# Splitting the spread of v into four transfers, and loading the x tile two slots later into two buffers

## What was changed

The one transfer per half of VB that carried both 64-row blocks of v (a pattern of three dimensions) becomes two plain ones of 64 rows by 64 columns, so four issues a tile in place of two; TensorE waits for 64 on the semaphore in place of 32. The load of x moves from lag 5 to lag 7 and from ahead of the store and the spread of v to behind them, and its ring shrinks from four buffers to two.

```diff
--- before.py
+++ after.py
@@ -145,7 +145,7 @@
 
 
     tab, tab64, tab32, Pm, mT, wc, PT, xt, r = columns(
-        later.free_rows, 512 + TABLES["table"], TABLES["table64"], TABLES["table32"], 2 * H * D, 4 * P, 4 * P, 4 * P, 4 * P,
+        later.free_rows, 512 + TABLES["table"], TABLES["table64"], TABLES["table32"], 2 * H * D, 4 * P, 4 * P, 4 * P, 2 * P,
         2 * P)
     tab64, tab32 = tab64[0:D, :], tab32[0:32, :]
     qk, ta = columns(later.keys, 40 * D, 9 * 32)
@@ -153,7 +153,7 @@
     sq, xTt = columns(later.shifted, 18 * (D + 1), 4 * P)
     Pm = Pm.rearrange("p (b h d) -> p b h d", b=2, h=H)
     mT, wc, PT = (v.rearrange("p (c n) -> p c n", c=4) for v in (mT, wc, PT))
-    xt, r = xt.rearrange("p (b n) -> p b n", b=4), r.rearrange("p (b n) -> p b n", b=2)
+    xt, r = (v.rearrange("p (b n) -> p b n", b=2) for v in (xt, r))
     xTt = xTt.rearrange("p (b n) -> p b n", b=4)
     qk = qk.rearrange("p (b h d) -> p b h d", b=4, h=10)
     sq = sq.rearrange("p (b h d) -> p b h d", b=2, h=9)
@@ -211,8 +211,8 @@
     loaded, factors_in = sem("loaded"), sem("factors_in")
     made = sem("made")
     prods, weights_kept = sem("prods"), sem("weights_kept")
-    stored = [sem(f"stored{i}") for i in range(2)]
-    x_in, xT_in, v_spread, v_kept = ([sem(f"{k}{i}") for i in range(4)] for k in ("x_in", "xT_in", "v_spread", "v_kept"))
+    x_in, stored = ([sem(f"{k}{i}") for i in range(2)] for k in ("x_in", "stored"))
+    xT_in, v_spread, v_kept = ([sem(f"{k}{i}") for i in range(4)] for k in ("xT_in", "v_spread", "v_kept"))
     sined, scores_kept, gate_args = sem("sined"), sem("scores_kept"), sem("gate_args")
     projected, kqv_copied, squared = sem("projected"), sem("kqv_copied"), sem("squared")
     roped, mean_sq, inv_rms, k_normed = sem("roped"), sem("mean_sq"), sem("inv_rms"), sem("k_normed")
@@ -250,10 +250,6 @@
             a = Tile(at, 0)
             if a.t + 2 < tiles:
                 load(a.t + 2)
-            f = Tile(at, 5)
-            if f.live:
-                f.free(sp, y_added, 4)
-                sp.dma_start(xt[:, f.u4, :], x[bass.ds(f.t * P, P), :]).then_inc(f.ring(x_in), 16)
             n = a.t - 18
             if a.live and 0 <= n < len(later.loads):
                 if n == 0:
@@ -276,10 +272,14 @@
             if e.live:
                 e.wait_ring(sp, v_kept, 16)
                 e.free(sp, summed, 4)
-                for h in range(2):
-                    sp.dma_start(VB[D * h:D * h + D, e.u4, :, D * h:D * h + D],
-                                 v_dram[e.t * P:e.t * P + P, :].rearrange("(q k) d -> k q d", q=2)
-                                 ).then_inc(e.ring(v_spread), 16)
+                for q in range(2):
+                    for h in range(2):
+                        sp.dma_start(VB[D * h:D * h + D, e.u4, q, D * h:D * h + D],
+                                     v_dram[bass.ds(e.t * P + D * q, D), :]).then_inc(e.ring(v_spread), 16)
+            f = Tile(at, 7)
+            if f.live:
+                f.free(sp, y_added, 2)
+                sp.dma_start(xt[:, f.u2, :], x[bass.ds(f.t * P, P), :]).then_inc(f.ring(x_in), 16)
             g = Tile(at, 10)
             if g.live:
                 g.wait(sp, x1_done)
@@ -361,7 +361,7 @@
                 if h.t == 0:
                     pe.wait_ge(weights_kept, 2)
                 h.wait(pe, PT_copied)
-                h.wait_ring(pe, v_spread, 32)
+                h.wait_ring(pe, v_spread, 64)
                 h.free(pe, mT_copied, 1)
                 for q in range(2):
                     last = nc.tensor.matmul(
@@ -520,7 +520,7 @@
                 k.wait(dve, y_done)
                 k.wait_ring(dve, x_in, 16)
                 k.free(dve, x1_done, 2)
-                V.tensor_tensor(r[:, k.u2, :], ps_y, xt[:, k.u4, :], ALU.add).then_inc(y_added, 1)
+                V.tensor_tensor(r[:, k.u2, :], ps_y, xt[:, k.u2, :], ALU.add).then_inc(y_added, 1)
             if b.live:
                 b.wait(dve, squared)
                 b.free(dve, inv_rms, 2)
```

## The computation

```python
q = rmsnorm(rope((h @ w_qc @ w_qup)))          # 8 heads of 64
k = rmsnorm(rope(h @ w_k)); v = h @ w_v        # one k and one v of 64 for all heads
mixed = g0 * comp_out + g1 * sel_out + g2 * sw_out   # each one: probabilities @ v (or block means of v)
y = einsum(mixed, w_out_group) @ w_out
x = layernorm(x + y)
```

## The kernel as it stood

| what | value |
|---|---|
| median of three runs | 597.24 us |
| the profiled execution | 597.24 us, span 595.4 us |
| mean granted TensorE clock | 0.954 |
| busy: PE, DVE, ACT, POOL | 84%, 81%, 73%, 73% |
| DMA queue q1 (all of SP's transfers) | 66230 packets, 27.8% of 16 engines |
| self-attention's adds of x (L523) | 32, from 47.5 us to 224.0 us |

### Profiler output for the unedited kernel

How to read it: one execution, slowest core, us unless ns; L and a number is a source line. 1 busy time by engine, 2 the same in 40 slices (tenths; PEclk the granted TensorE clock), 3 DMA queues, 4 the chain that set the end, 5 groups by cost and what they waited for, 6 DMA issues and landing times.

```text
span 595.4 us, 17434 instructions
## 1 busy us (share of the span) xinstructions
PE 500.4 (84%) x5258; PEld 391.4 (66%) x5258; DVE 479.7 (81%) x1710; ACT 433.8 (73%) x1290; POOL 437.4 (73%) x446
## 2 busy tenths in 40 slices
PE   6758888888888786999999999853888979999861
PEld 3446666666666573677777777652878879888720
DVE  2678999999999877488899889984888768999612
ACT  3689999999999864688898777531566656768704
POOL 6678989898989676157666798888777777788722
PEclk9889999999999898899999999985899999999987
DMA  2155565664462221111111111113332332723152
GB/s 70 38 214 218 210 253 206 258 183 135 132 212 55 72 56 52 38 37 42 42 41 42 42 42 43 43 51 87 82 78 79 80 83 75 216 78 90 53 177 70
DMA packets 71503, 60.69 MB, mean 102 GB/s; under 512 B 21592, under 2 KB 64758, under 8 KB 69110
## 3 DMA queue, kind: packets, MB, share of 16 engines
q1 hardware_dynamic: 66230, 50.03, 27.8%
q0 software_dynamic: 4608, 8.50, 4.3%
q10 hardware_dynamic: 576, 1.05, 0.6%
HBM read 28.50 MB, written 32.08 MB: 102 GB/s over the span
## 4 chain that ended last, share of the span: by engine, by line
POOL 23%; issue 21%; PE 20%; DVE 16%; ACT 12%; DMA 5%; SPq 0%; DVEq 0%; POOLq 0%; ACTq 0%
ACT l_weights L394 9%; POOL l_keys L1066 8%; POOL disp_dram L817 6%; POOL l_rs L1061 4%; PE ps L348 3%; PE ps L1473 2%; PE ps L325 2%; POOL y_dram L1627 2%; DMA y_dram<-l_keys,l_blk 2%; PE ps L337 2%; PE ps L1493 2%; POOL l_W1l L1074 2%; DVE a_ms L527 2%; PE ps L355 1%; PE ps L320 1%
## 5 line engine op out<-in xcount | busy, mean ns | idle before, releaser
L1627 POOL DMA_INDIRECT y_dram<-l_keys,l_blk x80 | 83.7, 1046 | 25.8 <-issue 21.9
L394 ACT ACTIVATE l_weights<-ps,a_nb,a_rinv 128x64 f32<-128x64 f32 x256 | 99.7, 412 | 3.2 <-DVE a_nb L517 1.7
L817 POOL DMA_INDIRECT disp_dram<-l_R,x_pos x64 | 64.4, 1006 | 17.6 <-issue 17.0
L1066 POOL TENSOR_TENSOR l_keys<-x_kT,l_table 128x1024 f32<-128x1024 f32 x32 | 61.4, 1921 | 10.8 <-PE ps L882 10.8
L483 POOL TENSOR_TENSOR a_rinv<-a_ms,a_halfneg 128x10 f32<-128x10 f32 (+1 forms) x32 | 62.2, 1945 | 2.8 <-DVE a_ms L527 2.0
L1134 DVE TENSOR_REDUCE x_mx<-ps 128x16 f32<-128x1024 f32 x32 | 39.1, 1222 | 19.3 <-PE ps L882 19.1
L394 ACT ACTIVATION_READ_ACCUMULATOR l_weights<-ps,a_nb,a_rinv 128x1 f32 x256 | 54.3, 212 | 0.0
L449 POOL TENSOR_TENSOR l_R<-l_weights,a_pa 128x512 f32<-128x512 f32 x32 | 33.4, 1043 | 23.2 <-DVE a_pc L611 23.2
L355 PE MATMUL ps<-l_R,l_shifted 128*128 128x512 f32 x64 | 37.9, 676 | 14.7 <-DVE l_R L523 11.4
L1493 PE MATMUL ps<-l_table,l_keys 128*128 x320 | 43.9, 280 | 6.9 <-ACT l_keys L1578 6.7
L1565 ACT ACTIVATE l_keys<-ps,l_blk 128x128 f32<-128x128 f32 x80 | 25.1, 364 | 32.7 <-PE ps L1493 32.2
(11 more groups left out here) (235 smaller groups left out, 1648.2 us busy)
## 6 DMA issues: line engine op xcount, KB each, us to landing
disp_dram<-l_R SPq DMA_DIRECT2D x16, 1048.0 KB, 4.3
l_blk<-disp_dram SPq DMA_DIRECT2D x80, 65.5 KB
l_shifted<-in_xT SPq DMA_DIRECT2D x32, 64.0 KB, 2.0
l_R<-in_x SPq DMA_DIRECT2D x32, 64.0 KB, 1.9
l_W1h<-v_dram SPq DMA_DIRECT2D x64, 32.0 KB, 2.4
x_dram<-a_xo SPq DMA_DIRECT2D x32, 64.0 KB, 1.8
l_W1l<-in_w SPq DMA_DIRECT2D x4, 512.0 KB
x_xa<-x_dram SPq DMA_DIRECT2D x32, 64.0 KB, 1.8
```

The source lines that it names most:

```text
L394: last = nc.scalar.activation(E[:, e.u4, g, :], ps_Sh[:, g % 2, g // 2, 0:D], ACT.Exp, bias=nb[:, e.u2, g:g + 1], scale=rinv[:, e.u4, g:g ...
L817: nc.gpsimd.indirect_dma_start(out=disp[:, :], out_offset=bass.IndirectOffsetOnAxis(ap=pos[:, B, k_, j:j + 1], axis=0), in_=R[:, t, k_, :] ...
L1066: G.tensor_tensor(KB[:, c.t % 3, :, :, :], kT[:, c.u4, :].rearrange("p (b k) -> p b k", b=2).unsqueeze(2).to_broadcast([P, 2, 8, T]), hm[: ...
L1627: G_.indirect_dma_start(out=Y[:, :], out_offset=bass.IndirectOffsetOnAxis(ap=blk[:, (2 * q + j) % NB, PLACE:PLACE + 1].bitcast(I32), axis= ...
```

## A guess before measuring

The loop between TensorE, ScalarE, VectorE and GpSimd was taken to set the pace; SP's +0.5 to +1.24 us fitted its 2.3 us of free time, so the path's sum was 0 us: 597 us, range 592.5 to 602.5.

## Measured

The edit cost 0.91% of the run time.

The kernel got slower: median 601.74 us (595.84 to 604.24, 20 runs) against 596.94 us before, a ratio of 1.0091 with a 95% interval of 1.0068 to 1.0114, which is 5.4 us. The forecast was 597 us, no change.

The account below looks back on a forecast made before the run.

Parts of the forecast that it names:

- The pace is set by the engines, not by SP.: Self-attention slots, every 6.03 us: paced by the TensorE, ScalarE, VectorE, GpSimd loop; SP waits 2.2 us each for ScalarE's copy.
- Four issues cost SP at most 2.48 us, into 2.3 us of free time.: SP's list in a self-attention slot: two issues added a tile, +0.5 to +1.24 us into 2.3 us free.
- The x load lands with 3.4 us to spare.: Load of x behind the four spreads: starts near 162.2 us, lands about 164.1, read by the add at 167.6.
- Two buffers add no wait.: Ring of the x load: its buffer is free from 155.5 us on, before the load starts near 162.2 us.
- The strongest way to the other side: four issues take 4.8 us, SP ends past its next store, 610 us.: SP's slot ends 1.3 us past its next store of v; 610 us if ten slots pass that to the engines.
- the outcome given a chance of 0.78: Whole kernel: time within 1% of before; faster by over 1% had 0.08, slower by over 1% 0.14.
- a sum of 0 us on the path: Path that sets the kernel's end: the change was claimed to add 0 us in all.

## Afterwards

### Why the prediction was wrong: SP's free time was taken from one slot, without the stalls

**Main cause.** The two additional issues a tile made the list of SP, the engine that issues the transfers, longer than a pipeline slot in the slots that also carry a 1 MB fill: 6.6 us a slot, issued without a pause, against 4.3 us of work in a slot of 6.0 before. The engines followed: nine slots (from the add at 76.71 to that at 136.30 us of the trace) took 59.6 us, and the same nine 54.1 us before. The engines then waited for transfers that SP issued too late, above all the load of x, for which the add waited 8 times, 6.4 us in all. The stretch from the 1st to the 18th add of x grew from 102.0 to 107.5 us, and that is the measured loss of 0.9% (5.4 us). With the late load of x, two unread transfers a tile at the same place and the spread of v left in two pieces, the stretch took the same, 107.7 us (the whole 603.15 us, ratio 1.0128).

**"The pace is set by the engines, not by SP."** Right for the kernel before and for the changed kernel outside the fill stretch. With the change it is wrong inside it: in fifteen slots in a row, the last four of them behind the 1 MB fills, SP never waited for ScalarE's copy of v, and these waits fell from 71.9 us in 32 slots to 33.7 us in 17.

**"Four issues cost SP at most 2.48 us, into 2.3 us of free time."** This is the step that failed, in both of its terms. The bare size was right: four took 2.37 us in most slots without a fill. But in the fill stretch they mostly took 3.4 us, against 1.5 us on average for the pair of before (1.24 us in six of eleven slots), and single other issues (the store of v, the transposed x, the load of x, the store of x1) took 0.5 to 1.6 us longer than usual. So SP's work in a slot grew from 4.3 to 6.6 us, by 2.3 us and not by at most 1.24. The free time was read off a single slot behind the fills, and was 1.7 us on average in the fill slots, not 2.3. What does not fit is 0.6 us a slot. The halving of the fills shows the part of their size: with fills of 0.5 MB the four took mostly 2.4 to 3.2 us and the stretch 102.6 us, 0.6 us more than before the change. The Trainium skill (DMA: Bandwidth & Descriptors, Issuing engines are not separate DMA queues) says that the time to initiate a DMA is usually small relative to the DMA itself. In this trace it is not: 0.6 us of issue for a spread that lands in 2.4 us, so here the measurement decides.

**"The x load lands with 3.4 us to spare."** True of one slot, but the lateness of SP adds up. At 0.6 us a slot the 3.4 us would last five or six slots; a store of v whose issue took 2.03 us (at 69.08 us) shortened that, and the add waited for x first at 83.72 us, in the fourth slot in which SP had no pause. The late load by itself was harmless: with the two spreads of before it ran at 0.9998 of the time before. With the split alone the ratio was 1.0042, with both 1.0091; with the load of x back ahead of the spreads, still with two buffers, it was 1.0049. These intervals touch each other, and the stretch to the 18th add tells it more sharply: 102.0 us with the late load alone, 105.8 with the split alone, 105.5 with the load back ahead of the spreads, 107.5 with both (one trace each). So the split makes SP late, and the late load takes away the lead that would hide part of it: alone it costs nothing, and behind the split 1.7 us. The larger part of the loss, 3.8 us, came without the late load, because the store of x1 runs out of lead next (VectorE waited 3.7 us for it with the split alone).

**"Two buffers add no wait."** Right: SP waited 0.7 us in all for the buffer of x, in two slots, where with four buffers and the early load it had waited 7.3 us in six.

**"The strongest way to the other side: four issues take 4.8 us, SP ends past its next store, 610 us."** The mechanism was the real one, at 3.4 us rather than 4.8 and 0.6 us a slot rather than 1.3. The row for it stood in the prediction (a pair that took 2.40 in place of 1.24 us). It was treated as an accident of single slots, when such stalls came in nearly every slot of the fill stretch. The time, 601.74 us, lies inside the range (up to 602.5 us) and within 1%, the outcome given a chance of 0.78. That is luck: the range was drawn from the scatter of three runs around a sum of 0 us on the path, and the path lost 5.4 us.

**What stays open.** What holds an issue was not isolated. The size of the fill has a part in it, but is not the whole of it. With fills in every second slot the four issues were also slow, 2.6 to 3.9 us, in slots that had none; and in the changed kernel the first four spreads of all took 3.29 us (from 26.18 us on), before the first fill was issued at 30.13 us. Nor does a large transfer hold every issue behind it until it has landed: in the kernel before, fills took 4.3 us to land (median of 16), and a pair whose issue began 2.5 us after that of a fill (at 87.60 us) took its usual 1.24 us.

### What to carry to other kernels

An engine that issues transfers in order has a budget like any other: add up its issues per pipeline slot, with the durations that the trace shows in the stretch where its list is longest, the stalls included, and compare that with the slot, since a mean of its waits over the kernel hides the full slots. An overrun of a tenth of a slot adds up until it has used the lead of the transfer with the least, so two edits that are each nearly free (more issues, a shorter lead) can cost together. Splitting one transfer into two of half the size moved the same bytes here and doubled the issue time (1.24 to 2.37 us a tile).

### What the runs showed of the hardware

- The time of an issue on SP is not fixed. A plain one was seen at 0.33 to 0.48 us (the store of v at 0.33 us after a pause of SP, at 0.43 us without one), a spread of 64 rows by 64 columns at about 0.6 us, the same as one of twice the bytes. In the fill stretch of the changed kernel single ones took much longer: 2.03 us for a store of v, 1.70 us for the transposed x. Four spreads right behind a 1 MB transfer ended 4.3 to 4.4 us after its issue in nine of eleven slots, and 5.4 and 4.9 us after it in the other two.
- The stall did not sit in the issues that were added: of four in a row behind a fill the first two took 2.12 us and the last two 1.26 us.
- The load of x took 0.43 us to issue ahead of the spreads and 0.58 us right behind them, with nothing else changed in it. With the store of x1 it was the other way round: 0.59 us when it came right behind the spreads, 0.43 us when the load of x stood between.
